# Other order of the units, of the weight sums and of the layers on top in a factorization kernel

**Profiler page.** One profiled execution on the slowest core, in us unless ns is written; L12 is line 12 of the kernel. 1 busy time (PEld: TensorE's weight loads), 2 busy tenths in 40 slices (PEclk: granted clock), 3 DMA queues, 4 the chain that ended last, 5 costly groups with the idle time before them and its releaser, 6 DMA issues.

```text
span 375.7 us, 11560 instructions
## 1 busy us (share of the span) xinstructions
PE 323.7 (86%) x4680; PEld 298.8 (80%) x4680; DVE 203.2 (54%) x834; ACT 233.9 (62%) x774; POOL 252.3 (67%) x262
## 2 busy tenths in 40 slices
PE   1899936249998999899989998998699879989897
PEld 1677735248998999899989988988698878889797
DVE  4336999933665565555646663655455544554201
ACT  1578566187667766776686667666676557556601
POOL 5777887877777777777777777777777777740000
PEclk9999996699999999999999999999999999999999
DMA  7801001010100010000101000100010001100000
GB/s 220 312 14 16 11 9 16 9 16 14 16 16 16 14 16 16 16 16 15 16 13 17 15 17 15 15 15 15 15 16 14 16 15 17 15 10 2 3 2 0
DMA packets 10773, 9.79 MB, mean 26 GB/s; under 512 B 4664, under 2 KB 8896, under 8 KB 10720
## 3 DMA queue, kind: packets, MB, share of 16 engines
q0 software_dynamic: 8192, 4.21, 7.5%
q1 hardware_dynamic: 2528, 4.84, 3.8%
HBM read 9.03 MB, written 0.00 MB: 24 GB/s over the span
## 4 chain that ended last, share of the span: by engine, by line
POOL 66%; issue 21%; PE 10%; DMA 1%; ACT 1%; POOLq 0%; DVE 0%; SPq 0%
POOL emb L278 66%; PE WA L726 4%; PE M L739 1%; PE PA L687 1%; DMA emb<-in_table,rows 1%; PE QB L698 1%; DMA base<-in_bases 1%; PE M L758 1%; PE M L749 0%; POOLq L81 0%; ACT h L358 0%; PE T L711 0%; PE T L787 0%; PE M L750 0%; PE ET L787 0%
## 5 line engine op out<-in xcount | busy, mean ns | idle before, releaser
L278 POOL DMA_INDIRECT emb<-in_table,rows x256 | 251.6, 983 | 80.4 <-issue 77.8
L726 PE MATMUL WA<-TS,RX 128*128 128x128 f32 x896 | 111.0, 277 | 1.0 <-ACT TS L285 1.0
L726 PEld LDWEIGHTS WA<-TS,RX 128*128 128x128 f32 x896 | 104.6, 192 | 4.1 <-issue 4.0
L584 DVE COPY TS<-T 32x64 f32<-32x64 f32 x256 | 55.5, 217 | 76.7 <-PE T L711 69.7
L285 ACT ACTIVATE eblk<-ET 32x256 f32<-32x256 f32 x128 | 48.7, 380 | 55.3 <-PE ET L674 53.0
L687 PE MATMUL PA<-eblk,zP 128*128 128x132 f32 x512 | 75.0, 282 | 1.9 <-ACT TS L285 1.1
L552 DVE TENSOR_TENSOR zQ<-ET,eT 128x1024 f32<-128x1024 f32 x32 | 39.2, 1225 | 65.2 <-ACT eT L285 65.1
L285 ACT ACTIVATE TS<-T 32x64 f32<-32x64 f32 (+1 forms) x320 | 66.5, 208 | 7.7
L687 PEld LDWEIGHTS PA<-eblk,zP 128*128 128x128 f32 x512 | 66.7, 195 | 2.7 <-ACT TS L285 1.3
L546 DVE TENSOR_TENSOR zP<-ET,eT 128x224 f32<-128x224 f32 (+6 forms) x224 | 47.7, 289 | 0.0
L285 ACT ACTIVATE TS<-PA 128x396 f32<-128x396 f32 (+1 forms) x96 | 44.5, 463 | 2.7 <-PE PA L687 1.6
(11 more groups left out here) (87 smaller groups left out, 290.5 us busy)
## 6 DMA issues: line engine op xcount, KB each, us to landing
emb<-in_table,rows POOLq DMA_INDIRECT x256, 2.4
TS<-in_W SPq DMA_DIRECT2D x8, 256.0 KB, 5.6
wt<-in_W_top SPq DMA_DIRECT2D x2, 512.0 KB, 8.3
y1w<-in_W_rows SPq DMA_DIRECT2D x1, 448.0 KB, 6.7
TS<-in_W_rows SPq DMA_DIRECT2D x1, 448.0 KB, 7.3
sym<-in_W_cols SPq DMA_DIRECT2D x1, 264.0 KB, 3.0
TS<-in_W_cols SPq DMA_DIRECT2D x1, 264.0 KB, 3.3
idc<-in_ids SPq DMA_DIRECT2D x1, 128.0 KB, 2.1
```

Of the source, the lines that this page charges most:

```text
L278: eng.indirect_dma_start(emb[par][:, g, :], None, table, bass.IndirectOffsetOnAxis(rows[:, k, g:g + 1], 0))\
L584: eng.tensor_copy(view(ts[32 * q:32 * q + 32, :, :], P * REST + b0, [[4 * P, 2], [P, 4], [1, 8]]), view(src, q, [[C17, 2], [4, 4], [C33, 8 ...
L726: m = eng.matmul(WA[:, 0:P], C[:, kt, :], TS[k % 2][:, slot_of(kt), :], start=(kt == 0), stop=(kt == KT - 1))
```

**Timings so far.**

| what | before |
|---|---|
| median of 3 runs | 376.28 us (376.24 to 376.7) |
| the profiled execution | 377.52 us, span 375.7 us |
| PE busy | 323.7 us (86%) |
| PE weight load busy | 298.8 us (80%) |
| DVE busy | 203.2 us (54%) |
| ACT busy | 233.9 us (62%) |
| POOL busy | 252.3 us (67%) |
| mean granted TensorE clock | 0.982 |
| chain that ended last | POOL 66%, issue 21%, PE 10%, DMA 1%, ACT 1% |

**Reference program.**

```python
res, x = [], e
for W in (W0, W1):                       # W0: (32*32, 128), W1: (32*128, 128)
    z = einsum('bhd,bmd->bhmd', e, x).reshape(b, 32 * x.shape[1], 32)
    x = einsum('bpd,pj->bjd', z, W)
    res.append(x)
z = concatenate(res, axis=1).sum(-1)     # (1024, 256)
h = concatenate([z, dense_ctx], axis=1)  # (1024, 272)
h = maximum(h @ W_top1 + b_top1, 0)      # 512
h = maximum(h @ W_top2 + b_top2, 0)      # 256
y = h @ W_top3                           # (1024, 1)
```

**Change tried.** The pairs within a group of 8 fields are laid out in blocks (4x4, two of 2x2, 4x1) and not by distance, so `products` and the sums have fewer, larger operations. The sums are split into high, low, cross and rest parts, spread over units 0 to 5, and `weights` waits for each part by itself; after most additions VectorE waits for its own addition to be finished (`door`). C is stored back into the slots that it came from. Within a unit, two trios come first, then the pairs across, then the third trio; the next unit's transposes come last, so ahead of the next unit's filling work. Three units are transposed ahead during the first stage. ScalarE copies ET once to eT, VectorE starts on eT_made, and eblk is copied from eT. The second layer of tile 6 is done in units 28 to 30; in the other tiles it is spread over four units. The top network is spread: `hidden1` at the end of a tile's last unit, `hidden2` and `result` in the units behind.

The diff, cut to its core:

```diff
-        NZ = 11
+        NZ = 8
+    BLOCKS = ((0, 0, 4), (HALF, 0, 2), (HALF + 4, 4, 2), (HALF + SUB, 0, 1))
...
-        Y2_PER = 7
-        C_TO = (0, 3, 6, 10, CB)
-        Y1_AT, L1_AT, L2_AT, Y_AT = 8, 9, 10, 11
+        FIRST_UNIT = ((), (), (), (0, 1, 2, 3), (4, 5, 6, 7), (8, 9, 10, 11), (12, 13), ())
+        def pieces(k):
+            if k == 0:
+                return (0, 16, 28, 44, KT)
+            if k == END - 1:
+                return (0, 18, 38, KT, KT)
+            return (0, 9, 22, 41, KT)
...
-        EARLY_AT = (8, 18)
+        EARLY_AT = (10, 20, F - 1)
+        def ahead(u):
+            if u == 1:
+                return 3
+            return u + 1 if 3 <= u < ALL - 1 else None
...
             # scalar
-            def eblk_copy(u):
-                eng.wait_ge(et_made, u + 1)
-                wait(eng, t3_made, u - 1)
-                for v in range(NQ):
-                    copy(dst, ET[r, ...]).then_inc(eblk_made, 1)
-                copy(eT[:, :], ET[:, 0:GROUPS * F]).then_inc(eblk_made, 1)
+            def e_copy(u):
+                eng.wait_ge(et_made, u + 1)
+                copy(eT[:, :], ET[:, 0:GROUPS * F]).then_inc(eT_made, 1)
+            def eblk_copy(u, v):
+                if v == 0:
+                    eng.wait_ge(eT_made, u + 1)
+                    wait(eng, t3_made, u - 1)
+                copy(dst, eT[r, :]...).then_inc(eblk_made, 1)
...
             # vector
+            def door(s):
+                eng.wait_ge(s, sums[s])
...
             def own_adds(X, e, second):
-                for s in range(1, SUB) if second else range(0, SUB):
-                    n = SUB - s if s else 4
-                    add(dst, dst, rt(...), ...)
+                for at, g, w in BLOCKS:
+                    add(dst, dst, rt(...), s_done)
+                    if w != 2 or g > 0:
+                        door(s_done)
...
             def products(u, part):
-                if part == 0:                       # zQ, 128x1024, first
-                    eng.wait_ge(eblk_made, (NQ + 1) * (u + 1))
-                    eng.tensor_tensor(view(across, ...), ...)
-                if part == 1:
-                    for s in range(1, 5):
-                        apart(s)
+                if part == 0:                       # zP: 128x512, 2 of 128x128, 128x128, 128x128
+                    eng.wait_ge(eT_made, u + 1)
+                    wait(eng, t3_made, u - 1)
+                    wait(eng, p_made, TRIOS * (u - 1))
+                    ...
+                if part == 1:                       # zQ
+                    eng.tensor_tensor(view(across, ...), ...)
...
-            own_sums(0)
+            own_firsts(0)
+            own_seconds(0)
+            all_products(1)
             early_sums()
-            for u in range(ALL):
-                if u > 0:
-                    for part in range(3):
-                        rest_copies(u - 1, part)
-                if len(EARLY_AT) <= u + 1 < ALL:
-                    for part in range(3):
-                        products(u + 1, part)
-                if u < 3:
-                    late_sums(u)
+            high_sums()
+            rest_copies(0, 0)
+            rest_copies(0, 1)
+            all_products(2)
+            rest_copies(1, 0)
+            rest_copies(1, 1)
+            all_products(3)
+            rest_copies(2, 0)
+            rest_copies(2, 1)
+            low_sums()
+            for u in range(UNITS, ALL):
+                rest_copies(u - 1, 0)
+                all_products(u)
+                rest_copies(u - 1, 1)
+                if u == UNITS:
+                    cross_sums()
+                if u == UNITS + 1:
+                    rest_sums()
...
             # tensor
-            for t in range(TOTAL):
-                u, r = divmod(t, TRIOS)
-                if r == 0 and len(EARLY_AT) <= u + 1 < ALL:
-                    emb_transposes(u + 1)
-                triples(t)
-                if r == TRIOS - 1:
-                    across_triples(u)
-                    other_triples(u)
-                ...                                 # weights, second, first, hidden1, hidden2, result
+            for u in range(ALL):
+                fill(u)                             # weights, second, first, hidden2, result
+                triples(TRIOS * u)
+                triples(TRIOS * u + 1)
+                across_triples(u)
+                other_triples(u)
+                triples(TRIOS * u + 2)
+                if UNITS < u < ALL - 1 and u % UNITS == UNITS - 1:
+                    hidden1(u // UNITS - 1)
+                if ahead(u) is not None:
+                    emb_transposes(ahead(u))
+            hidden2(END - 1)
             last_tile()
```

More of the change, by code:

```diff
@@ L3 @@
 from contextlib import ExitStack
+import collections
 import itertools
@@ L24, with part_pairs @@
 Y1T = 7
-def off(s):
-    return sum(SUB - r for r in range(1, s))
+def part_pairs():
+    pairs = [(a, 4 + b) for a in range(4) for b in range(4)]
+    pairs += [(4 * n + a, 4 * n + 2 + b) for n in range(2) for a in range(2) for b in range(2)]
+    pairs += [(2 * j, 2 * j + 1) for j in range(4)]
+    return pairs
 def pair_columns():
@@ L37, in pair_columns @@
         f0 = SUB * p
-        for s in range(1, SUB):
-            for i in range(SUB - s):
-                cols[32 * p + off(s) + i] = (f0 + i, f0 + i + s)
+        for n, (a, b) in enumerate(part_pairs()):
+            cols[32 * p + n] = (f0 + a, f0 + b)
         for i in range(4):
@@ L211, in dlrm_cin_tower, with c_slot, c_four, c_bank @@
         Y1_SLOTS = (ONES, ACROSS, REST1, REST + 4, REST + 5, REST + 6, REST + 7)
-        Y2_PER = 7
-        C_AT = SLOTS_TILE - 4
-        C_TO = (0, 3, 6, 10, CB)
-        Y1_AT, L1_AT, L2_AT, Y_AT = 8, 9, 10, 11
+        KT_ORDER = [*range(HALF, F), *range(HALF), *range(F, KT)]
+        W_ORDER = (4, 5, 6, 7, 0, 1, 2, 3, 8, 9, 10, 11, 12, 13)
+        ON_M = (0, 2, 4, 5, 6, 7, 8, 9, 10, 11, 12, 13)
+        FIRST_UNIT = ((), (), (), (0, 1, 2, 3), (4, 5, 6, 7), (8, 9, 10, 11), (12, 13), ())
         L1_BANKS = (PA[0][:, 0:P], PA[1][:, 0:P], QB[0][:, 0:P], QB[1][:, 0:P])
         L2_BANKS = (T3[:, 0:P], ET[:, 0:P])
[L223 to L235, removed]
-        EARLY_AT = (8, 18)
+        def pieces(k):
[4 more added lines that the diff above has]
+            return (0, 9, 22, 41, KT)
+        def c_slot(kt):
+            if kt < F:
+                return RT[:, kt, 0:P]
+            if kt < F + HALF:
+                return QC[:, kt - F, :]
+            n = 4 * (kt - F - HALF)
+            return TH[:, n:n + 4, :].rearrange("p c x -> p (c x)")
+        def c_four(q):
+            if q < F // 4:
+                return RT[:, 4 * q:4 * q + 4, 0:P]
+            if q < (F + HALF) // 4:
+                return QC[:, 4 * q - F:4 * q - F + 4, :]
+            n = 16 * (q - (F + HALF) // 4)
+            return view(TH[:, :, :], THIRD * n, [[P, 4], [1, P]])
+        def c_bank(n):
+            return M[:, :, :] if n in ON_M else WA[:, :].rearrange("p (a l) -> p a l", l=L)
+        def by_vector(u):
+            return 2
+        def kept_before(u):
+            return 5 * sum(by_vector(v) for v in range(u))
+        def also_before(u):
+            return 5 * sum(NQ - by_vector(v) for v in range(u))
+        EARLY_AT = (10, 20, F - 1)
[3 more added lines that the diff above has]
+            return u + 1 if 3 <= u < ALL - 1 else None
         block = ctx.enter_context(nc.Block())
@@ L378, in _ @@
                     rx_copy(h // 2)
-                if h in EARLY_AT:
-                    eblk_copy(EARLY_AT.index(h))
+                for i, at in enumerate(EARLY_AT):
+                    if h == at:
+                        e_copy(i)
+                    if at < h <= at + NQ:
+                        eblk_copy(i, h - at - 1)
             eng.wait_ge(tower_loaded, 16 * 5)
             copy(wt3[:, :, 0], vec[:, N1 + N2:]).then_inc(wt3_made, 1)
-            for t in range(TOTAL):
-                u, r = divmod(t, TRIOS)
-                if r == 0 and len(EARLY_AT) <= u + 1 < ALL:
[L386 to L405, removed]
@@ L406, in _ @@
-            across_copy(ALL - 1)
-            for j in range(2, NQ):
+            for u in range(ALL):
+                k, i = divmod(u, UNITS)
+                mine = list(FIRST_UNIT[u]) if u < len(FIRST_UNIT) else []
+                others = list(range(by_vector(u - 1), NQ)) if u > 0 else []
+                if u == 1:
+                    for v in range(NQ):
+                        eblk_copy(2, v)
+                if u == 2:
+                    e_copy(3)
+                if u >= len(EARLY_AT):
+                    if u > 3:
+                        e_copy(u)
+                    if k >= 2 and i == 0:
+                        hidden1(k - 2)
+                    if 0 < len(mine) < 5:
+                        c_copy(mine.pop(0))
+                    for v in range(NQ):
+                        eblk_copy(u, v)
+                while mine or others:
```

(231 more changed lines are left out.)

121 lines of the change are left out of this document (44 added, 77 removed).

**Estimate beforehand.** The prediction took the 256 gathers, not TensorE, to bound the kernel, and the change to move the work behind the last one: 376.3 - 8.4 - 1.15 - 0.6 + 0.5 - 0.5 = 366.1 us, range 362.5 to 370.

**Effect.** Change in run time: -3.9%.

The changed kernel takes 362.16 us (median of 4 runs, 361.88 to 362.86) where the kernel before, run beside it, takes 376.46 us (median of 4 runs): a ratio of 0.9608, 95% interval 0.9586 to 0.9631. That is 14.3 us less; 10.2 were forecast, and the range ended at 362.5. In the experiments one run in six without the waits and one in nine of the kernel before was slow; the ratios are of the others.

A forecast was written before the change was run, and what follows sets the result against it.

The forecast's parts named there:

- 8.4 us of unit 30 and tile 6: Unit 30's triples and the rest of tile 6's second and first layers, 335.3 to 343.75 us, move ahead of unit 31's transposes.
- a wait of 1.15: TensorE's wait for the relu of tile 6, 1.15 us, claimed to be covered by unit 31's triples.
- one of 0.6: The short wait ahead of 354.03 us, claimed to be covered by hidden2, about 0.6 us.
- 0.5 comes on it: New way from transposes over eT to zP, about 3 us, nearly all covered by hidden1: 0.5 us lost.
- half a microsecond to spare: Last 74.9 us before unit 31's transposes: TensorE busy 66.0 plus the moved 8.4, so 74.4 us, fits.
- the room at 60 to 80 us: TensorE busy only 8.9 of 20 us, waiting for VectorE's sums; claimed to be filled with weight transposes.
- the early backlog: TensorE's early backlog, claimed to be removed by filling the room at 60 to 80 us; no size given.
- The strongest opposite case: Units stall on copies or new waits, 10.4 us against the gathers' 10.0; 28 units lose 11 us: 377.5 us; slower 0.04.
- the shorter sums give back 0.5 us of the stretched gathers: While VectorE adds: fewer additions with waits between them may give back 0.5 us of the gathers' stretch.
- the 9 us by which they were stretched: Gathers take 328.4 us from first to last start where 255 steps of 1.25 would take 319, stretched while VectorE adds.

**Why the time came out lower than the range.**

The main cause of the 14.3 us is the order of the work around the last gather: it gives 9.9 of the 15.2 us between the two profiled executions. The other 5.3 us come from gathers that end earlier, as VectorE's waits between its additions let them through.

**That the gathers and what stands behind them set the end: right.** In the kernel before, TensorE waited for the last gather until 334.9 us and then worked 40.8 us more. With unit 31's transposes put back ahead of unit 30's work in the changed kernel, and nothing else, it took 373.24 us instead of 362.16; about 2 of these 11 us are a lower clock behind the idle stretch that this makes, the rest is the work itself.

**That 8.4 us of unit 30 and tile 6, a wait of 1.15 and one of 0.6 leave that path, and 0.5 comes on it: right in the main, with the two waits mis-sized in opposite directions.** The sum is 9.65 us; measured from unit 31's transposes to the end, 40.8 us became 30.9, so 9.9. The 8.4 us stand in the rows. The two waits were read from the chain, which shows what came last and not how long TensorE stood still; TensorE's own rows of the kernel before show that:

```profile
348.34 2.05 PE L758 MATMUL M<-h,wt 128*128 128x128 f32 x16 [0.56 <-ACT h L358]
354.03 9.62 PE L726 MATMUL WA<-TS,RX 128*128 128x128 f32 x84 [1.00 <-ACT TS L285]
```

So the wait for the relu was worth 0.56 us, as six matmuls of unit 31 ran beside it, and the other one 1.00: 1.56 together, where 1.75 was put down. That their sum came out is luck. What came on the path is a wait of 0.62 us for ScalarE's copies ahead of the third trio, while the way over eT to zP was wholly covered by the 2.7 us of hidden1: the size held, at another place, which is luck too.

**That all of it fits ahead of the gather, with half a microsecond to spare, and that the room at 60 to 80 us removes the early backlog: nearly right for the fit, wrong for the backlog.** The last gather landed at about 328.7 us, 2.4 us (the median from issue to landing) from its start at 326.3, and unit 31's transposes started at 329.6, so TensorE was late by 0.9 us. From 289.3 us on it had waited for no gather, and it lost 0.91 us in a wait for ScalarE's relu at 311.6. The room at 60 to 80 us was used, 14.6 us busy instead of 8.9, but the backlog lasted longer and not shorter: between 80 and 200 us TensorE waited for no gather in either kernel, before it did so again from 225 us on, after only at 279.7. Its transposes now stand behind a whole unit's work, so it has to be further ahead to meet the gathers. The strongest opposite case, in which every unit would have taken 10.4 us and the whole 11 us more (which on 366.1 is 377.1, and not 377.5), did not come: the gathers' 10 us stayed the pace.

**That the shorter sums give back 0.5 us of the stretched gathers: wrong in size, and this is the step that failed.** The forecast started from the premise that the change doesn't touch the gathers. It saw the 9 us by which they were stretched and where these come from, VectorE's additions, and took nearly all of them as fixed. Measured, the last gather starts 6.2 us earlier; less the 0.9 us by which TensorE was late, 5.3 us reach the end. What gives them is the wait of VectorE for its own addition, which stands between most additions of the changed kernel. Without these waits, and all else as changed, one gather took 12.77 us instead of 0.95, the last one started at 340.7 us, and the kernel took 375.59 us, nearly the time of before. With such waits as the only change to the kernel before, the last gather started 5.5 us earlier, at 327.0.

So the sum is 9.9 + 5.3 = 15.2 us between the two profiled executions, and 14.3 between the medians. The low end of the range, 362.5 us, left 3.6 us for all that was uncertain, while one term alone could range from 0 to 9.

**What the two levers need.** The waits alone made the kernel before slower, 386.1 us: its 123 small additions hold C up, TensorE could transpose it only at 88.7 us instead of 72.5, and TensorE then bound to the end. The changed kernel without the waits, with its sums in blocks, is the one in which a gather was held for 12.8 us. In the same way the transposes of the last unit alone, moved behind unit 30's triples in the kernel before, gave 382.55 us: 15.3 us of work stood behind the gather of unit 30, and the gathers come every 10 us. What the layout in blocks, the sums spread over units 0 to 5, or another split of the second layer are worth by themselves was not tried.

**Which additions hold a gather, and for how long.** The Trainium skill says in "SBUF — State Buffer", section "Who interferes with whom", that VectorE and GpSimd share a pair of SBUF ports, that the one that comes second is blocked for the whole instruction of the other, and that a VectorE instruction with two SBUF inputs contends with a GpSimd instruction that reads SBUF. The traces agree on which instructions do it: gathers are long beside additions, whose inputs all lie in SBUF (RT, RX), and keep their 0.95 us beside the products of the units, of whose inputs one lies in PSUM (ET). They differ on for how long: with additions back to back the gather was held not for one of them (0.18 to 1.2 us) but for the 12.8 us of the whole row, and with a wait between the additions it was not held so long (at most 1.8 us beside the same additions).

**What to carry to other kernels.**

Where a paced stream of transfers sets the time, list what TensorE has to do behind the last one in program order, and move everything that doesn't depend on it ahead; move the whole row of stages and not only the last, as the work between one unit's gathers and the next unit's has to fit into their interval (10 us here). Look for single instructions of the paced engine that are longer than their median (maximum beside median in the line's view): such stretch comes back at the end as far as the engine behind it is in time (5.3 of 6.2 us here), and a wait between the disturbing instructions can remove it. Such a wait cost 0.12 us here, and a small addition 0.13, so count what the waits hold up before putting them in. And take the worth of a wait from the idle time in the engine's own rows: the chain shows what came last, though the engine may have worked beside it.

**What the runs showed of the hardware.**

- A gather issued by GpSimd can be held by a row of VectorE additions as a whole: 12.77 us beside 13.2 us of additions without waits. Beside the same additions with waits 10 of 13 gathers took less than 1 us, and the longest 1.82. In the kernel before, additions without waits stretched a gather to at most 2.3 us. Why they let it through sooner, no run here shows.
- Even with waits, an addition of about 1 us can stretch the gather that it meets: to 1.50 us beside the one of 128x512 at 41.2 us in the changed kernel, and to 1.51 us beside the same one in the kernel before with waits. The longest there, 2.55 us, met the one of 128x1024 at 86.8 us, which took 1.89.
- A wait of VectorE for its own addition cost about 0.12 us: the same 30 additions of 8 to 56 elements took 4.04 us without and 7.72 us with it, 3.7 us over 30.
- After an idle stretch of 8.4 us, TensorE's granted clock was 0.61 on average over the next 6 us, between its two levels of 1.2 GHz (0.5) and 2.4 GHz (1.0), and the first matmuls took nearly twice as long. So this idle stretch cost about 2 us more than itself. The Trainium skill, "TensorE: Matmul & The Clock Gate", section "What's actually happening", says that the throttled clock is the default and that activity releases it; the trace agrees, with 20 matmuls in 4.42 us after the wait and in 2.40 us without it.
